# A graph layer on one core: shared norm statistics, earlier sort steps, bfloat16 bias products and a shifted cut of the expert chunks

**Trace summary.** How to read it: one execution, slowest core, us unless ns; L and a number is a source line. 1 busy time by engine, 2 the same in 40 slices (tenths; PEclk the granted TensorE clock), 3 DMA queues, 4 the chain that set the end, 5 groups by cost and what they waited for, 6 DMA issues and landing times.

```text
span 2511.0 us, 36984 instructions
## 1 busy us (share of the span) xinstructions
PE 2159.2 (86%) x10197; PEld 1638.0 (65%) x10198; DVE 1343.9 (54%) x3284; ACT 1034.4 (41%) x1622; POOL 1329.6 (53%) x1356
## 2 busy tenths in 40 slices
PE   1666659999999945899999999899999899989998
PEld 1444436666666623677777777777777777777777
DVE  7888736663233224455555555555555555555555
ACT  4555525443333320334434443444344434343446
POOL 4930000005777767575757565666666575757540
PEclk9888859999999967899999999999999999999999
DMA  4222111112231133333333333333333333433370
GB/s 134 80 80 74 52 51 43 58 42 70 69 98 59 56 109 105 87 103 89 101 87 102 92 94 93 94 99 87 100 87 108 88 98 87 106 89 99 90 65 11
DMA packets 138299, 209.45 MB, mean 83 GB/s; under 512 B 47548, under 2 KB 101168, under 8 KB 138032
## 3 DMA queue, kind: packets, MB, share of 16 engines
q0 software_dynamic: 55840, 133.15, 20.6%
q10 hardware_dynamic: 57228, 66.83, 8.2%
q1 hardware_dynamic: 25092, 7.73, 1.4%
HBM read 177.88 MB, written 29.21 MB: 82 GB/s over the span
## 4 chain that ended last, share of the span: by engine, by line
PE 46%; POOL 16%; issue 13%; DVE 11%; ACT 8%; DMA 3%; DVEq 2%; ACTq 0%; POOLq 0%; SPq 0%
PE ps L928 15%; POOL edge_table L355 9%; POOL ring L372 7%; PE ps L958 4%; PE ps L960 4%; PE ps L959 3%; PE ps L883 3%; DMA ring<-xn_rows,gather_idx 3%; ACT h_h L703 3%; PE ps L984 3%; PE ps L985 2%; PE ps L986 2%; ACT whole L702 2%; PE ps L806 2%; PE ps L875 1%
## 5 line engine op out<-in xcount | busy, mean ns | idle before, releaser
L372 POOL DMA_INDIRECT ring<-xn_rows,gather_idx x1008 | 991.3, 983 | 560.2 <-issue 289.7
L702 ACT ACTIVATE whole<-ps,bn_t,bn_s 128x512 f32<-128x512 f32 (+1 forms) x416 | 320.2, 770 | 809.1 <-PE ps L960 690.3
L928 PE MATMUL ps<-ring,select 128*128 x2000 | 511.3, 406 | 115.6 <-SPq L431 64.2
L928 PEld LDWEIGHTS ps<-ring,select 128*128 128x128 f32 x2000 | 374.9, 198 | 235.3 <-issue 182.4
L355 POOL DMA_INDIRECT edge_table<-units,adr x233 | 229.0, 983 | 505.3 <-DVE adr L1195 431.9
L1365 DVE TENSOR_SCALAR select<-iota,row_of,recs 128x128 f32<-128x128 f32 x1000 | 297.2, 357 | 255.8 <-PE ps L928 186.5
L1411 DVE TENSOR_TENSOR h_l<-whole,h_h 128x512 fp32r<-128x512 f32 (+1 forms) x416 | 272.6, 673 | 204.3 <-ACT h_h L703 203.0
L703 ACT ACTIVATE h_h<-ps,bn_t,bn_s 128x512 fp32r<-128x512 f32 (+1 forms) x416 | 317.6, 763 | 0.0
L1404 DVE SCALAR_TENSOR_TENSOR x<-ps,rt,x 128x256 f32<-128x256 f32 x392 | 163.1, 477 | 163.1 <-PE ps L986 156.6
L984 PE MATMUL ps<-ew_h,h_h 128*128 128x256 f32 x784 | 231.2, 295 | 4.7 <-DVE x L1404 4.7
L985 PE MATMUL ps<-ew_l,h_h 128*128 128x256 f32 x784 | 220.9, 282 | 0.0
(11 more groups left out here) (217 smaller groups left out, 2897.4 us busy)
## 6 DMA issues: line engine op xcount, KB each, us to landing
ring<-xn_rows,gather_idx POOLq DMA_INDIRECT x1008, 2.8
xa<-in_x ACTq DMA_DIRECT2D x26, 512.0 KB, 3.7
xn_rows<-xa_n ACTq DMA_DIRECT2D x13, 512.0 KB, 3.8
xmid<-xmT ACTq DMA_DIRECT2D x13, 512.0 KB, 2.7
xmT<-xmid ACTq DMA_DIRECT2D x13, 512.0 KB, 6.2
xa_n<-xn_rows ACTq DMA_DIRECT2D x13, 512.0 KB, 6.3
cx<-xm_rows ACTq DMA_DIRECT2D x13, 512.0 KB, 4.7
xm_rows<-xa ACTq DMA_DIRECT2D x12, 512.0 KB, 3.5
```

The source lines that it names most:

```text
L372: pool.indirect_dma_start(ring[:, j, :], None, xn_rows, bass.IndirectOffsetOnAxis(ap=gather_idx[:, half, j % HALF:j % HALF + 1], axis=0),) ...
L702: nc.scalar.activation(whole[:, half, 0:w], src_, func, **k)
L928: mm(ps[:, 6, 0:D], select[:, t, :], ring[:, bass.ds((q % (RING // GT)) * GT + t, 1), :], start=False, stop=False).then_inc(tiles_used, 1)
```

**Timings so far.**

| what | value |
|---|---|
| median of the runs | 2511.89 us |
| the profiled execution, its own time | 2513.11 us |
| its span | 2511.0 us |
| mean granted TensorE clock | 0.946 |
| busy: TensorE, VectorE, ScalarE, GpSimd | 2159.2, 1343.9, 1034.4, 1329.6 us |
| chain of waits, shares of the span | TensorE 46%, GpSimd 16%, issue 13%, VectorE 11%, ScalarE 8%, DMA 3% |
| first sweep, 200 to 300 us | VectorE busy 82.77 us, TensorE 64.94 us |
| second sweep, 600 to 850 us | TensorE busy 250.00 us, VectorE 73.10 us |
| 850 to 900 us | TensorE busy 25.05 us, GpSimd 30.59 us |
| third sweep, 900 to 1000 us | TensorE busy 59.91 us, granted clock 0.70 and 0.75; GpSimd 75.77 us |
| third sweep, 1400 to 2000 us | TensorE busy 560.09 us, granted clock 0.99; GpSimd 390.56 us |

**Task.**

```python
xn = layernorm(x)                                       # rows of 256, eps 1e-5
gnn = segment_sum(edge_weight[:, None] * xn[dst], src)  # 100000 edges, 6250 rows
fx = xn
a  = linear_attention(layernorm(fx, ln1_w, ln1_b))      # Wx, bx, then q, k, v of 8 heads of 32
#      k is a softmax over all rows, kv = k^T v, q a softmax over 32, result @ Wo.T + bo
h  = a + fx
mix = gelu(layernorm(h, ln2_w, ln2_b) @ W1.T + b1) @ W2.T + b2 + h
x  = x + gnn + mix
z  = layernorm(x)                                       # then 8 experts on every row
w  = softmax(mean(z, 0) @ Wr + br)   # the leading axis has size 1, so this is one w for each row
y_e = relu(bn(relu(bn(z @ W1_e + b1_e)) @ W2_e + b2_e)) @ Wo_e + bo_e
out = x + sum_e w_e * y_e
```

**Modification.** One set of statistics serves both norms of the first sweep; VectorE's add of keys times values comes ahead of a chunk's third sort step, where it has one. Five sort steps come between the sweeps and in the head of the second, so that the sort ends after four steps of the second sweep instead of five. The two bias rows are split into three bfloat16 parts and added by a three-row bfloat16 product. The third sweep's chunks are 2, 4, ..., 4, 3 blocks, and the three empty blocks behind block 49 are gone.

```diff
-BLOCKS = CHUNKS * CT
+BLOCKS = TILES
+LEAD = 2
+TAIL_C = TILES - LEAD - (CHUNKS - 2) * CT
+SORT_AB = 5
-SORT_B_END = -(-(len(NET) - sum(SORT_A)) // SORT_B)
+SORT_B_END = -(-(len(NET) - sum(SORT_A) - SORT_AB) // SORT_B)
...
-            def norm(i, b, k):
-                act.wait_ge(ax_stats, 2 * i + k + 1)
-                nc.scalar.activation(sd[:, :], mv[:, :, 1], ACT.Sqrt, bias=eps_ln[:, 0:1]).then_inc(ax_sd, 1)
+            def norm(i):
+                act.wait_ge(ax_stats, i + 1)
+                nc.scalar.activation(sds[:, 0, :], mv[:, :, 1], ACT.Sqrt, bias=eps_ln[:, 0:1])
+                nc.scalar.activation(sds[:, 1, :], mv[:, :, 1], ACT.Sqrt, scale=1.0 + LN_EPS,
+                                     bias=eps_twice[:, 0:1]).then_inc(ax_sd, 1)
...
             def b_first():
-                for part in (q_exps, q_evac, y_sqrt, y_evac):
-                    part(0, 0)
+                q_exps(0, 0)
+                sort_copies(1)
+                q_evac(0, 0)
+                sort_copies(2)
+                y_sqrt(0, 0)
+                y_evac(0, 0)
...
-                    ins = mm(tile(0, j), ones[0:1, :], bo_row[0:1, :], start=False, stop=True)
+                    ins = mm(tile(0, j), bias_ones[:, :], bias_rows[:, 0, :], start=False, stop=True)
...
-                    ins = mm(tile(6, j), ones[0:1, :], b2_row[0:1, :], start=False, stop=True)
+                    ins = mm(tile(6, j), bias_ones[:, :], bias_rows[:, 1, :], start=False, stop=True)
...
             def c_first():
-                for k in range(CT):
+                for k in range(LEAD):
                     block_sum(0, k, 0)
                     block_sum(0, k, 1)
-                turn_x2(0)
-                router(0)
+                turn_x2(0, LEAD)
+                router(0, LEAD)
                 pe.wait_ge(ew_split, EW // 2)
                 pe.wait_ge(bn_ready, 2)
-                first(0, 0, CW)
+                first(0, 0, LEAD * P)
...
+            V.memset(bias_ones[:, :], 1.0)
+            link(V.tensor_copy(bias_part[0][:, :, :], bias_in[:, :, :]))
+            link(V.tensor_tensor(bias_of[:, :, :], bias_in[:, :, :], bias_part[0][:, :, :], ALU.subtract))
+            link(V.tensor_copy(bias_part[1][:, :, :], bias_of[:, :, :]))
+            link(V.tensor_tensor(bias_of[:, :, :], bias_of[:, :, :], bias_part[1][:, :, :], ALU.subtract))
+            link(V.tensor_copy(bias_part[2][:, :, :], bias_of[:, :, :]))
...
             def norm(i, b, it, sort=0):
                 v.wait_ge(ax[b], 16 * (it + 1))
                 row_stats(xa[b], CT, stats, mv, ax_stats)
                 sort_steps(sort)
-                v.wait_ge(ax_sd, 2 * i + 1)
+                v.wait_ge(ax_sd, i + 1)
                 v.wait_ge(axn_stored[b], 16 * (it + 1))
-                normalize(xa_n[b], xa[b], CT, mv, sd, rstd).then_inc(axn, 1)
-                v.wait_ge(axn, i + 1)
-                row_stats(xa_n[b], CT, stats, mv, ax_stats)
-                sort_steps(sort)
-                v.wait_ge(ax_sd, 2 * i + 2)
-
-            def norm_end(i, b):
-                normalize(hn, xa_n[b], CT, mv, sd, rstd).then_inc(hn_ready, 1)
+                link(V.reciprocal(rstds[:, :, :], sds[:, :, :]))
+                for j in range(CT):
+                    ins = V.tensor_scalar(xa_n[b][:, j, :], xa[b][:, j, :], mv[:, j, 0:1], rstds[:, 0, j:j + 1], ALU.subtract, ALU.mult)
+                ins.then_inc(axn, 1)
+                if i:
+                    v.wait_ge(hn_T, i)
+                for j in range(CT):
+                    ins = V.tensor_scalar(hn[:, j, :], xa[b][:, j, :], mv[:, j, 0:1], rstds[:, 1, j:j + 1], ALU.subtract, ALU.mult)
+                ins.then_inc(hn_ready, 1)
...
             def a_step(i, b, it, nt, more, norms):
                 key_max(i, b, nt)
                 value_rows(i, nt)
                 if norms:
                     norm(i + 2, b, it + 1, sort=1)
-                    v.wait_ge(hn_T, i + 2)
-                    norm_end(i + 2, b)
                 else:
-                    sort_steps(2)
+                    sort_steps(1)
+                sort_steps(1)
+                add_kv(i, b)
                 sort_steps(SORT_A[i] - 2)
-                add_kv(i, b)
...
             ins.then_inc(kv_masked, 1)
+            sort_steps(1)
...
-            b_next(0, 0)
+            b_next(0, 0, sorting=True)
...
-            for k in range(CT):
+            for k in range(LEAD):
                 block(0, k, 0)
                 block(0, k, 1)
-                block_rows(0, k, 0, 16)
-                for c in range(k * EW // CT, (k + 1) * EW // CT, 2):
+                block_rows(0, k, 0)
+                for c in range(k * EW // LEAD, (k + 1) * EW // LEAD, 2):
```

More of the change, by code:

```diff
@@ L36 @@
 EW = LAYERS * EXP * KF
+BIAS_PARTS = 3
 HALF_AT = ((0, 0), (1, 0), (1, 1), (2, 1), (3, 0), (4, 0), (4, 1), (5, 1))
@@ L43 @@
 LAST_EC = E - (P - 1) * EC
-BLOCKS = CHUNKS * CT
+BLOCKS = TILES
+LEAD = 2
+TAIL_C = TILES - LEAD - (CHUNKS - 2) * CT
+C_LOOPED = (CHUNKS - 3) // 2
+assert LEAD * P >= MIN_W and 0 < TAIL_C <= CT and CHUNKS - 3 == 2 * C_LOOPED
 UNIT = 4
@@ L100, in build @@
         eps_bn = sb("eps_bn", [P, 1])
+        eps_twice = sb("eps_twice", [P, 1])
         head_mask = sb("head_mask", [P, P])
@@ L184, in build @@
             gT = mb("gT", [P, HM, CW])
+            bias_in, bias_of = mb("bias_in", [BIAS_PARTS, 2, D]), mb("bias_of", [BIAS_PARTS, 2, D])
+            bias_part = [mb(f"bias_part{q}", [BIAS_PARTS, 2, D], BF16) for q in range(BIAS_PARTS)]
+            bias_rows = mb("bias_rows", [BIAS_PARTS, 2, D], BF16)
+            bias_ones = mb("bias_ones", [BIAS_PARTS, P], BF16)
             ekT = gT[:, 0:2, :]
@@ L240, in build @@
         rows_ready, tiles_used, select_ready = sem("rows_ready"), sem("tiles_used"), sem("select_ready")
-        params, diag_zero, mix_done, ew_loaded, bn_ready = (
-            sem(n) for n in ("params", "diag_zero", "mix_done", "ew_loaded", "bn_ready"))
+        params, diag_zero, mix_done, ew_loaded, bn_ready, bias_ready = (
+            sem(n) for n in ("params", "diag_zero", "mix_done", "ew_loaded", "bn_ready", "bias_ready"))
         bn_var, bn_sd = sem("bn_var"), sem("bn_sd")
@@ L296, in ahead, with c_ahead, block_no, c_rows @@
             last(FULL, 0, FULL // 2)
+        def c_ahead(eng, first, step, last):
+            first()
+            step(0, 0, LEAD, CT)
+            with eng.Fori(0, C_LOOPED) as it:
+                for q in (0, 1):
+                    step(it * 2 + (1 + q), 1 - q, CT, CT)
+            step(CHUNKS - 2, (CHUNKS - 2) % 2, CT, TAIL_C)
+            last(CHUNKS - 1, (CHUNKS - 1) % 2, TAIL_C)
+        def block_no(i, k):
+            return k if isinstance(i, int) and i == 0 else i * CT + (LEAD - CT + k)
+        def c_rows(a, i, nt):
+            return a[bass.ds(block_no(i, 0) * P, nt * P), :].rearrange("(t p) d -> p t d", p=P)
         def half_block(eng, i, k, half):
-            a, z = (eng.value_load(group_i[0:1, bass.ds(i * CT + k + q, 1)], min_val=0, max_val=MAX_GROUPS) for q in (0, 1))
+            a, z = (eng.value_load(group_i[0:1, bass.ds(block_no(i, k) + q, 1)], min_val=0, max_val=MAX_GROUPS) for q in (0, 1))
             middle = (a + z) // 2
@@ L390, in _ @@
             small = [(lnp[:, 0, :], ln1_w), (lnp[:, 1, :], ln1_b), (lnp[:, 2, :], ln2_w), (lnp[:, 3, :], ln2_b),
-                     (bx_s[:, :], bx), (b1_s[:, :], b1), (bo_row[0:1, :], bo), (b2_row[0:1, :], b2),
+                     (bx_s[:, :], bx), (b1_s[:, :], b1), *((bias_in[q:q + 1, r, :], a) for q in range(BIAS_PARTS) for r, a in enumerate((bo, b2))),
                      (br_b[:, :], br), (ebo_s[:, :], ebo),
@@ L538, in a_first @@
             def a_first():
-                norm(0, 0, 0)
+                norm(0)
                 store_n(0, 0)
-                norm(0, 0, 1)
+                norm(1)
+                h_evac(0)
                 act.dma_start(xa[0][:, :, :], x_rows(x, 2)).then_inc(ax[0], 16)
-                h_evac(0)
                 mid_evac(0, 0, 0)
-                norm(1, 1, 0)
                 store_n(1, 1)
-                norm(1, 1, 1)
             def a_step(i, b, it, nt, more, norms):
                 w = CW if nt == CT else TAIL_ROWS
-                if norms and i + 3 < CHUNKS:
-                    act.dma_start(xa[1 - b][:, :, :], x_rows(x, i + 3)).then_inc(ax[1 - b], 16)
                 act.wait_ge(k_max, i + 2)
@@ L560, in a_step @@
                     h_evac(i + 1)
+                if norms and i + 3 < CHUNKS:
+                    act.dma_start(xa[1 - b][:, :, :], x_rows(x, i + 3)).then_inc(ax[1 - b], 16)
                 act.wait_ge(ek_T, i + 1)
@@ L565, in a_step @@
                 if norms:
-                    norm(i + 2, b, 0)
+                    norm(i + 2)
                 if more:
@@ L692, in _, with c_sqrt @@
                 nc.scalar.activation(ew_h[:, c:c + 2, :], ew_in[:, c:c + 2, :], ACT.Copy).then_inc(ew_high, 1)
-            def c_sqrt(i):
+            def c_sqrt(i, nt):
```

(149 more changed lines are left out.)

33 lines of the change are left out of this document (13 added, 20 removed).

**Effect.** New time over old: 0.9543, so faster.

The changed kernel takes 2396.48 us (median of 4 runs, 2393.91 to 2400.37) against 2511.86 us (4 runs, 2509.58 to 2512.85): ratio 0.9543, 95% interval 0.9527 to 0.956, 115 us less. Its profiled execution took 2393.91 us, with a span of 2392.2 us.

What follows compares the result with a forecast made beforehand. Three successive stretches bound it: VectorE in the first sweep, the later of second sweep and scatter, then the third sweep's gathers and steady pace. Gains 22 + 56 + 35 = 113 us gave 2400 us, range 2366 to 2438.

Steps and rivals of the forecast that it cites:

- the short first chunk: Third sweep's two-block lead chunk: first wait about 50 us less, its step some 92 us against 122.7, leaving about 20 us.
- the three stretches: First sweep, passage between the sweeps and the third, third sweep: gains of 22, 56 and 35 us, following each other.
- It remains the later by a little: Before the third sweep: the scatter still ends after the second sweep, so its whole 56 us gain counts.
- The bias term: Second sweep: one bfloat16 pass of about 0.2 us replaces two of 0.31; 101 products give 45 us.
- First sweep: Set by VectorE: 2.7 us on each of 11 chunks, 30 us, less 5 for bias split and 3 for sort steps.
- Third sweep: Lead chunk about 20 us, three empty blocks 11 us, padded last chunk about 4: together 35 us.
- the 4 that the forecast gave the end: End of the third sweep: the padded last chunk saves about 4 us.
- The three empty blocks: Third sweep: dropping them saves 11 us, counted as six halves of 1.93 us.
- The way to the other side: VectorE's extra steps eat first sweep's gain; starved lead chunk and narrower products cost 60 us more: about 2518 us; slower 0.02.

**Why the prediction was right.**

The forecast was 2400 us, range 2366 to 2438, and 2396.48 us was measured. The causes that it named are those that the runs show: one set of statistics, cheaper bias products, an earlier sort, fewer empty blocks. Two of its steps failed, on which of two ends comes last and on what the short first chunk is worth. That the sum came out so near is partly luck: 22, 56 and 35 us were forecast for the three stretches, 32.7, 47.7 and 38.4 are in the traces, so that misses of 11 and 3 us one way stand against 8 the other way.

**The main cause is that two limits of the third sweep's start moved at once.** Of the 119 us between the two traces 48, the largest part, lie between the head of the second sweep and the first gather. The third sweep waits for the scatter's table and for the second sweep's last rows, whichever comes later. The earlier end of the sort moved the first, the cheaper bias products moved both. With the sort late again the kernel took 2426.57 us (30 more), with float32 bias products 2433.81 (37 more), with both 2444.08 (48 more, not 67). From that last kernel, either gain alone is worth 10 or 17 us.

**Where the forecast failed: "It remains the later by a little".** "It" is the scatter. The forecast put the second sweep's end near 865 us, and so gave the whole 56 us of the scatter's earlier start to the total. But the last bias product of the kernel before began only at 875.7 us; TensorE's 25 busy us between 850 and 900 us, in the table of the kernel before, already said so. The load that waits for the rows stored last went out at 878.8 us, and the head of the table was back at 886.8, so the second sweep had about 8 us of slack, not some 20. The scatter did start 55.3 us earlier, measured from the second sweep's first hidden-layer product, but after the change the second sweep is the later, its last rows landing at 808.25 us with the scatter's last DMA issued by 800.5. So 47.7 us counted, and the traces add them up: from the first hidden-layer product to its last sum the second sweep got 41.0 us shorter, VectorE's wait behind that sum went from 9.9 to 5.1 us, and the load of the gather indices behind the wait from 3.7 to 1.8.

The bias term was about right, its working less so. A product went from 0.62 to 0.22 us, as forecast; 101 times 0.42 us is 42, not the 45 that the forecast wrote, and 41.0 us in the second sweep agree with 42.

**First sweep: right mechanism, undersized.** Forecast were 2.7 us a chunk from the single statistics and the add's earlier place, 30 us, less 8 for the split of the bias rows and the sort steps in the second sweep's head. From the first to the last value product the twelve chunks lost 37.5 us, 3.1 each. With the second statistics back the stretch was 23.9 us longer, with the add behind the third sort step 9.9 us, each good to about 5 us. The costs came out smaller: the first value product starts 4.2 us later (the split took VectorE 6.5 us, and one set of statistics less stands against it), and from the last value product to the first hidden-layer product there are 0.6 us more. 37.5 less 4.2 less 0.6 is the 32.7 measured.

**Third sweep: nearly the right sum, from the wrong place.** The short first chunk was to bring 20 us, its step taking 92 us. It took 118.1, though TensorE was busy for only 95.2 of them. The forecast knew that four blocks were still to be gathered in it, but 92 us is less than their gathers take: these issue one after another from the first block on, each 0.95 us with 0.30 between, and 976 serve 49 blocks, so about 80 for four blocks need 100 us and the 120 of the first six blocks 150. The short first chunk moves the wait from ahead of the chunk into it. With 4 blocks first and 1 last, the first eight block sums and four blocks of products took 59.0 us more than the first six and two in the changed kernel, against 61.2 us at the steady pace: nothing gained there. What the cut does gain is at the end. Two blocks more cost 47.7 us there instead of 61.2, a last chunk of one block taking 33.6 us and one of three 56.0; that it is the padding of the single block was not tried by itself. These 13.5 us stand against the 4 that the forecast gave the end. With 4 blocks first the sweep was 19.7 us longer, and 8.4 of these lie in the ten steps that both cuts share, for an unknown reason.

The three empty blocks were forecast at 11 us by their six half sums. The step with them took 92.0 us and without them 73.6, 18.4 us. They were also normalized, turned and sent through the router and the first expert product, which the forecast left out; how the 18.4 us divide was not measured.

**The way to the other side**, narrower products that cost 60 us more and sort steps that eat the first sweep's gain, did not come about: the lead chunk's step is 118.1 us, no longer than a full one, and the sort steps cost the second sweep's head about 3 us at most.

**What to carry to other kernels.**

Where a stage waits for two things that end within a few us of each other, a gain on one alone shows only a part of its worth; find both ends in the trace to the last store and the last table, and move them together. A shorter first chunk doesn't help while its operands come at a fixed rate; a longer last chunk did here, where the short one had been padded. Statistics that follow from the first set by arithmetic are worth taking off an engine whose chain sets the pace.

**What the runs showed of the hardware that was not expected.**

The weight load of a bias product got shorter too. Weight load (PEld) of the changed kernel, and of the kernel with float32 bias products, shortest, median and longest in ns:

```profile
L914 PEld LDWEIGHTS ps<-bias_rows,bias_ones x49: 90/91/91, 356.8 to 802.4; 3*128 3x128 bf16 x49
```

```profile
L914 PEld LDWEIGHTS ps<-bias_in,ones x98: 181/182/184, 361.7 to 847.2; 1*128 1x128 f32 x98
```

A bfloat16 load of 128 columns takes 91 ns, a float32 one 182 ns, and float32 needs two. The Trainium skill, "TensorE: Matmul & The Clock Gate", section "Weight-path perf modes — Fast Weight Load (FWL) and DoubleRow", says that a faster weight load is on for 128 weights of a type other than FP32 and measured about twice as fast; the two rows agree.

An indirect DMA held GpSimd as long whether it scattered 128 small units (median 958 ns in the changed kernel) or gathered 128 rows of 1 KB (946 ns), each with 0.30 us to the next. So one gather starts every 1.25 us.

The third sweep of programs that are alike in it isn't equally long: 1575.3 to 1596.4 us from the first gather to the end over the five kernels that share the changed kernel's third sweep but differ elsewhere, and 1579.9 in the changed kernel. Effects below some 15 us are not to be read from the total alone; the stretches of the trace tell more.
